# Attention with routed experts on one core: row loads, stack loads, masks and the expert chain in another order

## The chip, the cores and the metric

One core of one Trainium2 chip. The metric is the time of the device for one execution in microseconds, as the median of three timed runs; a fourth execution was profiled.

## The reference

The input is `x` of 4 batches x 1024 tokens x 256. Of each token the layer norm is taken, attention and a mixture of experts are computed from it, and their gated product is added to the input:

```python
xn = _layernorm(x, axis=-1)
s = _L0_attn_ref(xn, w_qkv, b_qkv, w_out, b_out)    # 16 heads of 16, causal softmax
g = _silu(_L0_ffn_ref(xn, w_gate_router, w_gate_proj, w_up_proj, w_down_proj))
x = x + s * g
```

The mixture has 8 experts with hidden size 96: a router scores them, the two best of a token are weighted by a softmax of their scores, and each computes `silu(gate) * up` and a down projection.

## The kernel before, in words

One program per engine is written out by hand, with semaphores between them; each engine works strictly in the order of its own program. Matrix operands are split in a high and a low part and multiplied in three products (`three`), so that float32 comes out.

The batches follow each other (`for b in range(B)`). Of each batch:

- **Projections.** TensorE transposes the tokens (`transpose_tokens`), multiplies them for values and router scores (`project_values`), ranks the chosen experts (`rank`) and makes queries and keys (`queries_keys`). ScalarE and VectorE copy and split these (`read_values`, `qk_high_part`, `qk_low_part`). VectorE finds each token's experts and its slot in a list of rows sorted by expert (`who_takes`, `where_placed`), GpSimd writes the tokens there by 16 indirect DMAs (`scatter`). In between runs the end of the batch before it: `to_tokens`, `normalise`, `to_features`, `project`, `gate`, `residual`.
- **Stacks.** Queries and keys are laid into a stack of 16 heads in four quarters (`quad`), by 12 DMAs of 128 KB on SP's queue each (`load_stack`); four DMAs add a row of shifts that keeps the exponentials in range (`load_shift`, after `mid_split`). Quarters 0 and 2 use stack 0, quarters 1 and 3 stack 1.
- **Chunks.** 36 chunks `c` (4 quarters of 9). Each makes two steps of scores `n = 2c, 2c + 1` (`scores`), their exponentials on ScalarE (`exponential`), the causal masks of diagonal blocks on GpSimd (`masks`), and two chunks later the product with the values (`weigh_values`, 8 or 16 matmuls on four column groups).
- **Experts.** The sorted rows make 23 tiles of 128. Tile `i` enters in chunk `i` and goes through four chunks: `rows_to_features(i)` (two transposes; ahead of them the tile's owner is read into a register, the `value_load` at L602), `gate_up(i)` one chunk later, `hidden_to_features(i)` two later, `down(i)` three later. ScalarE and VectorE do their part in the same chunks (`rows_high`, `rows_low`, `gate_tanh`, `gate_times_up`, `hidden_high`, `hidden_low`, `rows_out`). So the first 26 chunks hold experts and the last 10 attention alone. SP loads the rows (`load_rows`) and stores the results (`store_rows`).
- **Gathers.** From step `GATHER_AT` = 54 on, GpSimd gathers the experts' results by 16 indirect DMAs, one a step between its masks; VectorE combines them (`combine`), ScalarE takes a tanh (`out_tanh`), VectorE finishes the silu (`silu`). What doesn't fit in the chunks follows behind them.

The order of a chunk on TensorE is written in its chunk loop:

```python
if c < NTILES: rows_to_features(b, c)
if 0 <= c - 1 < NTILES: gate_up(b, c - 1)
scores(b, 2 * c)
if c < FFN_CHUNKS: scores(b, 2 * c + 1)
if 0 <= c - 2 < NTILES: hidden_to_features(b, c - 2)
if 0 <= c - 3 < NTILES: down(b, c - 3)
if c >= PV_LAG: weigh_values(b, c - PV_LAG)
```

Row transposes and hidden transposes share one bank of PSUM, gate/up and down another, so each waits until the other has been read (`xs_low`, `ht_low`, `hid_done`, `y_done`).

Of the kernel before, what the change touches and what calls it, by code (L numbers as in the profile page):

```python
# [33 lines left out]
NEG = -3.0e38  # L34

# [53 lines left out]

FFN_CHUNKS = NTILES + 3  # L90
GATHER_AT = 2 * (FFN_CHUNKS + 1)
SECONDS = 4
COMBINE_CHUNK = GATHER_AT // 2 + 3
TANH_AT = 2 * COMBINE_CHUNK + 2
TANHS = (BSTEPS - TANH_AT + 1) // 2
TOKENS_CHUNK = BCHUNKS - 5
NORM_CHUNK = 4


def masks_before(g):  # L100

    quad, chunk = divmod(g, NCHUNK)
    return 2 * (quad * MASKED + sum(map(bool, DIAGONALS[:chunk])))
# [7 lines left out]
def build(nc, x, w_qkv, b_qk, b_v, w_out, b_out, w_router, w_gu, w_down, head_of, out):  # L111
    ctx = ExitStack()
    with ctx:
# [18 lines left out]
        every = sb("every", [P, P], BF16)  # L132
        expert = sb("expert", [P, E])
# [43 lines left out]
        gap, gap_exp, prob = sb("gap", [P, NT]), sb("gap_exp", [P, NT]), sb("prob", [P, TOPK, NT])  # L177
# [3 lines left out]
        slot_f, slot = sb("slot_f", [P, TOPK, NT]), sb("slot", [P, TOPK, NT], I32)  # L181
# [68 lines left out]
        score_ready, exp_done, mask_done, pv_done, heads_done = (sem(n) for n in ("score_ready", "exp_done", "mask_done", "pv_done", "heads_done"))  # L250
# [58 lines left out]
        with nc.Block() as block:  # L309
            @block.sync  # L310
            def _(sp):
# [58 lines left out]
                for b in range(B):  # L370
                    sp.wait_ge(qk_low, NQK * (b + 1))
                    load_stack(b, 0)
                    sp.wait_ge(norms_ready, 3 * (b + 1))
                    load_stack(b, 1, (0,))
                    sp.wait_ge(mid_split, b + 1)
                    load_shift(0)
                    load_stack(b, 1, (1,))
                    load_shift(1)
                    if b:
                        store_results(b - 1)  # L380
# [4 lines left out]
                    sp.wait_ge(scattered, TOPK * NT * 16 * (b + 1))  # L385
                    for i in range(XS_BUFS):
                        load_rows(b, i)
                    if b + 1 < B:
                        sp.dma_start(tokens[:], x_v[b + 1]).then_inc(x_loaded, 16)
                    for c in range(1, BCHUNKS):  # L390
# [4 lines left out]
                        if c + XS_BUFS - 1 < NTILES:  # L395
                            load_rows(b, c + XS_BUFS - 1)
                        if 0 <= c - 4 < NTILES:
                            store_rows(b, c - 4)
                        if 1 <= quad and quad + 1 < NQ:
# [13 lines left out]
            def _(pool):  # L413
# [17 lines left out]
                nc.gpsimd.tensor_copy(before[:], flat)  # L431
# [49 lines left out]
                def masks(b, n):  # L481
                    columns = DIAGONALS[n // 2 % NCHUNK]
                    if not columns:
                        return
# [31 lines left out]
            def _(pe):  # L516
# [117 lines left out]
                def down(b, i):  # L634
# [3 lines left out]
                    elif i:  # L638
                        pe.wait_ge(y_done, NTILES * b + i)
# [711 lines left out]
```

## Time and profile before

| | us |
|---|---|
| median of three timed runs (782.42 to 784.01) | 783.27 |
| profiled execution, its own time | 778.06 |
| its span, first to last instruction | 776.2 |
| TensorE busy (78% of the span) | 608.4 |
| ScalarE busy (57%) | 441.8 |
| VectorE busy (49%) | 380.9 |
| GpSimd busy (33%) | 257.5 |
| mean granted clock of TensorE | 0.891 |

The busy time of an engine is the sum over stages in which it is not the same engine that limits, so a share of the span says little here; busy time by stage, timelines and waits say more. In the timeline a row gives the start, the duration, the engine, the line and what is written and read; a number in brackets is the idle time of the engine before it and who ended it. Durations of TensorE's matmuls are modelled and overlap, so their starts are what is read.

### The profile page before, as it was taken

The page shows a single profiled execution, that of the slowest core. Times are in us where ns is not written, and L with a number is a line of the kernel's source. Part 1 is how long each engine was busy: PE and PEld are TensorE (multiplying, and loading weights), DVE is VectorE, ACT ScalarE, POOL GpSimd, SP SyncE. Part 2 cuts the span into 40 slices and gives each one's busy share as a digit, 9 for nine tenths or more (in the row PEclk, how much of TensorE's full clock was granted, in tenths as well). Part 3 has the DMA queues.
Part 4 walks back from the last instruction along what each step waited for, and adds up shares of the span by engine and source line. Part 5 has one row for each costly group of instructions (what it writes and reads, how often), then busy time and mean ns, then how long its engine had stood idle before and what let it go on. Part 6 is the DMA issues. An engine that isn't in the chain of part 4 may idle for free.

```text
span 776.2 us, 14270 instructions
## 1 busy us (share of the span) xinstructions
PE 608.4 (78%) x4526; PEld 377.4 (49%) x4526; DVE 380.9 (49%) x1186; ACT 441.8 (57%) x776; POOL 257.5 (33%) x422
## 2 busy tenths in 40 slices
PE   1840999997883699998897199999888279999776
PEld 1730555553573355553486155554367245555235
DVE  6760356533674146552587035553377314444247
ACT  2440677778451477778553177777835047777741
POOL 5560121128274021216637011113827302121650
PEclk9975799999998599999799579999999759999969
DMA  9269336432249527442229924642326932744232
GB/s 304 101 144 151 95 93 128 106 85 80 84 116 155 170 69 136 99 112 64 88 70 170 180 83 101 128 104 67 94 69 143 139 104 69 144 104 100 64 101 70
DMA packets 61325, 87.02 MB, mean 112 GB/s; under 512 B 10290, under 2 KB 50356, under 8 KB 61108
## 3 DMA queue, kind: packets, MB, share of 16 engines
q1 hardware_dynamic: 55092, 69.12, 39.4%
q0 software_dynamic: 6144, 16.79, 8.2%
q8 instruction: 47, 0.77, 0.4%
q14 instruction: 42, 0.34, 0.2%
HBM read 32.26 MB, written 27.66 MB: 77 GB/s over the span
## 4 chain that ended last, share of the span: by engine, by line
PE 64%; DVE 9%; SPq 8%; POOL 7%; issue 6%; ACT 3%; DMA 2%; POOLq 0%; ACTq 0%
PE ps L718 16%; PE ps L703 11%; PE ps L271 11%; PE ps L272 7%; PE ps L273 7%; PE ps L609 5%; PE ps L632 3%; POOL ffn L478 2%; SPq L355 2%; POOL second L478 2%; POOL probs L490 2%; SPq L344 2%; SPq L343 2%; DMA xs<-xs_rows 1%; ACT probs L899 1%
## 5 line engine op out<-in xcount | busy, mean ns | idle before, releaser
L899 ACT ACTIVATE probs<-ps 128x1024 f32<-128x1024 f32 x288 | 288.6, 1023 | 45.3 <-PE ps L703 45.2
L490 POOL TENSOR_SCALAR_AFFINE_SELECT probs<-probs 128x256 f32<-128x256 f32 (+1 forms) x224 | 97.1, 449 | 388.7 <-ACT probs L899 387.9
L718 PE MATMUL ps<-probs,values 128*32 128x512 f32 (+3 forms) x1536 | 164.4, 525 | 27.1 <-POOL probs L490 27.1
L703 PE MATMUL ps<-q_stack,k_stack 50*128 50x512 f32 (+3 forms) x768 | 121.1, 408 | 2.7 <-ACT probs L899 2.6
L1127 DVE TENSOR_TENSOR xst_lo<-ps,xst_hi 128x256 fp32r<-128x256 f32 x92 | 39.1, 424 | 158.0 <-ACT xst_hi L852 157.0
L852 ACT ACTIVATE xst_hi<-ps 128x256 fp32r<-128x256 f32 x92 | 35.5, 385 | 124.5 <-PE ps L609 124.5
L609 PE MATMUL ps<-ident,xs 128*128 128x128 f32 x184 | 44.2, 325 | 74.3 <-DMA xs<-xs_rows 74.2
L609 PEld LDWEIGHTS ps<-ident,xs 128*128 128x128 f32 x184 | 19.9, 151 | 140.7 <-DMA xs<-xs_rows 75.3
L471 POOL DMA_INDIRECT xs_rows<-tokens,slot x64 | 63.8, 997 | 68.5 <-DVE slot L1051 50.2
L703 PEld LDWEIGHTS ps<-q_stack,k_stack 50*128 50x128 f32 x768 | 61.3, 196 | 49.6 <-ACT probs L899 30.8
L718 PEld LDWEIGHTS ps<-probs,values 128*32 128x32 f32 x1536 | 36.5, 112 | 64.3 <-issue 29.7
L1141 DVE TENSOR_TENSOR ht_lo<-ps,ht_hi 96x128 fp32r<-96x128 f32 x92 | 26.4, 287 | 82.0 <-ACT ht_hi L864 82.0
L271 PE MATMUL ps<-wgu_hi,xst_hi 128*128 x184 | 59.4, 323 | 0.0
L273 PE MATMUL ps<-wgu_hi,xst_lo 128*128 x184 | 53.2, 289 | 0.0
L272 PE MATMUL ps<-wgu_lo,xst_hi 128*128 x184 | 53.2, 289 | 0.0
L271 PE MATMUL ps<-wd_hi,ht_hi 96*128 x92 | 35.0, 380 | 14.7 <-DVE hidden L1137 10.1
L1147 DVE COPY y<-ps 128x256 f32<-128x256 f32 x92 | 37.8, 411 | 6.0 <-PE ps L273 5.8
L1184 DVE COPY heads<-ps 128x512 f32<-128x512 f32 x32 | 22.1, 691 | 37.7 <-PE ps L718 36.0
L271 PEld LDWEIGHTS ps<-wgu_hi,xst_hi 128*128 128x128 f32 x184 | 38.2, 208 | 3.5 <-issue 3.4
L831 ACT ACTIVATE qk_parts<-ps,bqk 128x512 fp32r<-128x512 f32 x32 | 21.6, 688 | 30.2 <-PE ps L273 22.3
L858 ACT ACTIVATE gate_half<-ps 128x96 f32<-128x96 f32 x92 | 23.1, 251 | 26.8 <-PE ps L273 26.4
L273 PEld LDWEIGHTS ps<-wgu_hi,xst_lo 128*128 128x128 f32 x184 | 38.1, 207 | 0.0
(164 smaller groups left out, 1109.0 us busy)
## 6 DMA issues: line engine op xcount, KB each, us to landing
q_stack<-qk_parts SPq DMA_DIRECT2D x96, 128.0 KB, 4.0
k_stack<-qk_parts SPq DMA_DIRECT2D x96, 128.0 KB, 4.0
xs<-xs_rows SPq DMA_DIRECT2D x92, 128.0 KB, 2.4
y_rows<-y SPq DMA_DIRECT2D x92, 128.0 KB, 1.7
tokens<-in_x SPq DMA_DIRECT2D x4, 1024.0 KB, 5.6
res<-in_x SPq DMA_DIRECT2D x4, 1024.0 KB, 5.3
out<-ffn SPq DMA_DIRECT2D x16, 256.0 KB, 3.0
xs_rows<-second SPq DMA_DIRECT2D x1, 2944.0 KB, 18.2
```

Source lines behind the costliest of these rows:

```text
L271: nc.tensor.matmul(o, wh, vh, start=first, stop=False)
L272: nc.tensor.matmul(o, wh, vl, start=False, stop=False)
L273: return nc.tensor.matmul(o, wl, vh, start=False, stop=last)
L471: nc.gpsimd.indirect_dma_start(out=xs_rows[:, :], out_offset=bass.IndirectOffsetOnAxis(ap=slot[:, k, t:t + 1], axis=0), in_=tokens[:, t, : ...
L490: last = nc.gpsimd.affine_select(out=diagonal, in_=diagonal, compare_op=ALU.is_ge, fill=0.0, base=0, pattern=[[0, diagonal.shape[1]], [1, ...
L609: last = nc.tensor.transpose(ps[:, ROWS_BANK, c * P:(c + 1) * P], xs[:, i % XS_BUFS, c * P:(c + 1) * P], ident[:])
L703: last = nc.tensor.matmul(ps[:, 2 * (n % 2) + side, col:col + q1 - q0], ks[at, p, j * P:(j + 1) * P], qs[at, p, q0:q1], start=True, stop=True)
L718: last = nc.tensor.matmul(ps[VW * h:VW * (h + 1), 4 + q0 // CH, q0 % CH:q0 % CH + q1 - q0], values[:, j, quad * QUAD + h, :], prob_slot(2 ...
L852: nc.scalar.activation(xst_hi[:, i % 2].rearrange("p c t -> p (c t)"), ps[:, ROWS_BANK, 0:D], ACT.Copy).then_inc(xs_high, 1)
L899: nc.scalar.activation(prob_slot(n), ps[:, 2 * (n % 2):2 * (n % 2) + 2, :], ACT.Exp).then_inc(exp_done, 1)
L1127: nc.vector.tensor_tensor(xst_lo[:, i % 2].rearrange("p c t -> p (c t)"), ps[:, ROWS_BANK, 0:D], xst_hi[:, i % 2].rearrange("p c t -> p (c ...
L1147: nc.vector.tensor_copy(y[:, i % 2], ps[:, GATE_BANK, 0:D]).then_inc(y_done, 1)
```

## The change

It moves work; what is computed stays, apart from the form of some masks.

- **SP, head of a batch.** The first four row loads stand ahead of the shift from the second batch on (behind it in the first). The second stack is loaded in chunks 1 to 6 of the first quarter, its shift in chunk 7, and the results of the batch before are stored in chunk 8.
- **Experts later in the first batch.** `ffn_start(0) = 2`: tile `i` enters in chunk `i + 2`; gathers, combinations and tanh shift with it.
- **Chunk order.** TensorE: down, row transposes, both scores, gate and up, hidden transpose, value products. ScalarE: the first exponential ahead of the gate's tanh. VectorE: `rows_out` first.
- **Masks.** Those of the last quarter go to VectorE: the minimum of the probabilities with a constant (`keep`) that is 3e38 on and above the diagonal and 0 below. GpSimd then only gathers there.
- **End of a batch.** Combinations and `silu` that don't fit in the chunks stand behind `where_placed` of the next batch, and their tanh behind its fourth query/key copy. `prob` and `slot` are kept for two batches. The next batch's token transposes begin a chunk earlier, `read_heads` a chunk later.

TensorE, in the loop of chunks. Before, between the scores and the next row transposes:

```order
L703 MATMUL ps<-q_stack,k_stack 128x512 x4
L632 MATMUL ps<-ident,hidden 96x128
L271 ISA
L271 MATMUL ps<-wd_hi,ht_hi 128x256
L272 REGISTER_ALU
L272 MATMUL ps<-wd_lo,ht_hi 128x256
L273 MATMUL ps<-wd_hi,ht_lo 128x256
L718 MATMUL ps<-probs,values 32x512 x4
L602 TENSOR_LOAD owner
L602 ISA x2
L609 MATMUL ps<-ident,xs 128x128 x2
```

Now, from one hidden transpose to the scores of the next chunk:

```order
L677 MATMUL ps<-ident,hidden 96x128
L766 MATMUL ps<-probs,values 32x512 x4
L297 ISA
L297 MATMUL ps<-wd_hi,ht_hi 128x256
L298 REGISTER_ALU
L298 MATMUL ps<-wd_lo,ht_hi 128x256
L299 MATMUL ps<-wd_hi,ht_lo 128x256
L647 TENSOR_LOAD owner
L647 ISA x2
L654 MATMUL ps<-ident,xs 128x128 x2
L748 MATMUL ps<-q_stack,k_stack 128x512 x4
```

The value products stood between the down products (`wd_hi`, `wd_lo`) and the register load of `owner`; now they stand ahead of down, and the load comes straight behind it.

SP, head of the second batch. Before, from the result stores on (the shift rows stand ahead of them, and the four `max_shift` rows are skipped by the branch):

```order
L360 DMA out<-ffn 128x2x256 x4
L382 TENSOR_LOAD exact
L382 ISA x2
L383 COMPARE_AND_BRANCH
L367 DMA q_stack<-max_shift_high 1x16x128
L367 DMA q_stack<-max_shift_low 1x16x128
L367 DMA q_stack<-max_shift_high 1x16x128
L367 DMA q_stack<-max_shift_low 1x16x128
L383 UNCONDITIONAL_BRANCH
L330 DMA xs<-xs_rows 128x256 x4
L389 DMA tokens<-in_x 128x8x256
```

Now, from the end of the first stack on:

```order
L370 DMA k_stack<-qk_parts 16x2x1024
L356 DMA xs<-xs_rows 128x256 x4
L381 DMA q_stack<-shift_high 1x16x128
L381 DMA q_stack<-shift_low 1x16x128
L381 DMA q_stack<-shift_high 1x16x128
L381 DMA q_stack<-shift_low 1x16x128
L406 TENSOR_LOAD exact
L406 ISA x2
L407 COMPARE_AND_BRANCH
```

The four row loads `xs<-xs_rows` moved from behind the branch to ahead of the first shift; the second stack, its shift and the stores of `out` have left this place.

VectorE, projections ahead of the third batch. Before, behind the slots:

```order
L1051 CAST slot<-slot_f 128x16
L1190 RECIPROCAL attn_sum<-ps 128x16
L1192 TENSOR_TENSOR attn<-ps,attn_sum 128x256
L1190 RECIPROCAL attn_sum<-ps 128x16
L1192 TENSOR_TENSOR attn<-ps,attn_sum 128x256
L1064 SCALAR_TENSOR_TENSOR qk_parts<-ps,bqk,qk_parts 128x512 x4
L1055 TENSOR_TENSOR ended<-tile_nof,tiles_b 1x161
```

Now:

```order
L1108 CAST slot<-slot_f 128x16
L1208 TENSOR_SCALAR ffn<-ffn,prob 128x256
L1210 SCALAR_TENSOR_TENSOR ffn<-second,prob,ffn 128x256
L1208 TENSOR_SCALAR ffn<-ffn,prob 128x256
L1210 SCALAR_TENSOR_TENSOR ffn<-second,prob,ffn 128x256
L1215 SCALAR_TENSOR_TENSOR ffn<-act_out,ffn 128x256 x4
L1258 RECIPROCAL attn_sum<-ps 128x16
L1260 TENSOR_TENSOR attn<-ps,attn_sum 128x256
L1258 RECIPROCAL attn_sum<-ps 128x16
L1260 TENSOR_TENSOR attn<-ps,attn_sum 128x256
L1121 SCALAR_TENSOR_TENSOR qk_parts<-ps,bqk,qk_parts 128x512 x4
L1112 TENSOR_TENSOR ended<-tile_nof,tiles_b 1x161
```

Two combinations and four `silu` (the form with `act_out`) came in ahead of `normalise(2)`; ahead of the second batch it is four and six.

The diff, cut to its core:

```diff
+def ffn_start(b):
+    return 2 if b == 0 else 0
+def gather_at(b):
+    return 2 * (FFN_CHUNKS + ffn_start(b) + 1)
...
-TOKENS_CHUNK = BCHUNKS - 5
+TOKENS_CHUNK = BCHUNKS - 6
+MASKS_OFF = 3 * STEPS
...
                     load_stack(b, 0)
-                    sp.wait_ge(norms_ready, 3 * (b + 1))
-                    load_stack(b, 1, (0,))
+                    if b:
+                        sp.wait_ge(scattered, TOPK * NT * 16 * (b + 1))
+                        for i in range(XS_BUFS):
+                            load_rows(b, i)
                     sp.wait_ge(mid_split, b + 1)
                     load_shift(0)
-                    load_stack(b, 1, (1,))
-                    load_shift(1)
-                    if b:
-                        store_results(b - 1)
...
-                    sp.wait_ge(scattered, TOPK * NT * 16 * (b + 1))
-                    for i in range(XS_BUFS):
-                        load_rows(b, i)
+                    if b == 0:
+                        sp.wait_ge(scattered, TOPK * NT * 16)
+                        for i in range(XS_BUFS):
+                            load_rows(b, i)
...
+                        if quad == 0:
+                            if chunk <= SIDES * PAIRS:
+                                side, n = divmod(chunk - 1, PAIRS)
+                                load_stack(b, 1, (side,), (n,))
+                            if chunk == SIDES * PAIRS + 1:
+                                load_shift(1)
+                            if chunk == SIDES * PAIRS + 2 and b:
+                                store_results(b - 1)
...
 # GpSimd: masks
-                    if not columns:
+                    if not columns or n >= MASKS_OFF:
                         return
...
 # TensorE: chunk loop
-                        if c < NTILES:
-                            rows_to_features(b, c)
-                        if 0 <= c - 1 < NTILES:
-                            gate_up(b, c - 1)
+                        i = c - ffn_start(b)
+                        if 0 <= i - 3 < NTILES:
+                            down(b, i - 3)
+                        if 0 <= i < NTILES:
+                            rows_to_features(b, i)
                         scores(b, 2 * c)
-                        if c < FFN_CHUNKS:
+                        if 0 <= i < FFN_CHUNKS:
                             scores(b, 2 * c + 1)
-                        if 0 <= c - 2 < NTILES:
-                            hidden_to_features(b, c - 2)
-                        if 0 <= c - 3 < NTILES:
-                            down(b, c - 3)
+                        if 0 <= i - 1 < NTILES:
+                            gate_up(b, i - 1)
+                        if 0 <= i - 2 < NTILES:
+                            hidden_to_features(b, i - 2)
                         if c >= PV_LAG:
                             weigh_values(b, c - PV_LAG)
...
 # ScalarE
                         if n == QKF - 1:
+                            if b:
+                                for t in range(tanhs(b - 1), NT):
+                                    out_tanh(b - 1, t)
                             square(b, 0, 0)
...
-                        if 0 <= c - 1 < NTILES:
-                            gate_tanh(b, c - 1)
                         exponential(b, 2 * c)
+                        if 0 <= i - 1 < NTILES:
+                            gate_tanh(b, i - 1)
...
 # VectorE
+                def late_masks(b, n):
+                    columns = DIAGONALS[n // 2 % NCHUNK]
+                    if not columns or n < MASKS_OFF:
+                        return
+                    dve.wait_ge(exp_done, BSTEPS * b + n + 1)
+                    for col in columns:
+                        block = prob_slot(n)[:, :, col:col + P]
+                        last = nc.vector.tensor_tensor(block, block, keep[:].unsqueeze(1).to_broadcast([P, SIDES, P]), ALU.min)
+                    last.then_inc(late_mask_done, 1)
...
+                        late_masks(b, 2 * c - 2)
+                        late_masks(b, 2 * c - 1)
...
                     if b + 1 < B:
                         where_placed(b + 1)
+                    for t in range(combines, NT):
+                        combine(b, t)
+                    for t in range(silus, NT):
+                        silu(b, t)
                     normalise(b, 2)
```

## Rows read from the trace of the kernel before

**Rows 1.** Busy time by stage: PE, PEld, DVE, ACT, POOL, clock, DMA, GB/s.
```profile
83.00:170.00 87.00, 84.06 (x646) 48.80 (x648) 45.14 (x151) 64.28 (x116) 14.94 (x35) 0.97 0.43 98
170.60:198.00 27.40, 20.39 (x176) 8.41 (x172) 10.23 (x20) 22.61 (x30) 21.20 (x31) 1.00 0.26 74
```

**Rows 2.** Timeline of chunks 7 and 8 of batch three: start, us, engine, line.
```profile
469.37 0.27 PE L273 MATMUL ps<-wgu_hi,xst_lo 128*128 x1
...
469.58 0.84 PE L703 MATMUL ps<-q_stack,k_stack 50*128 50x128 f32 x8
...
470.17 1.02 ACT L899 ACTIVATE probs<-ps 128x1024 f32<-128x1024 f32 x1 [0.24 <-PE ps L703]
470.26 0.25 DVE L1137 TENSOR_TENSOR hidden<-gate_half,ps 128x96 f32<-128x96 f32 x1
...
470.35 0.31 PE L632 MATMUL ps<-ident,hidden 128*96 128x128 f32 x1
...
470.76 0.38 PE L271 MATMUL ps<-wd_hi,ht_hi 96*128 x1
...
471.30 1.07 PE L718 MATMUL ps<-probs,values 128*32 128x256 f32 x16
471.39 0.29 DVE L1141 TENSOR_TENSOR ht_lo<-ps,ht_hi 96x128 fp32r<-96x128 f32 x1 [0.88 <-ACT ht_hi L864]
...
471.60 0.41 DVE L1147 COPY y<-ps 128x256 f32<-128x256 f32 x1
...
472.31 0.44 PE L609 MATMUL ps<-ident,xs 128*128 128x128 f32 x2
...
472.50 0.34 PE L271 MATMUL ps<-wgu_hi,xst_hi 128*128 x1
...
473.12 0.27 PE L273 MATMUL ps<-wgu_hi,xst_lo 128*128 x1
```

**Rows 3.** Register load, ns min/median/max, all and a long one; row transposes behind it.
```profile
L602 PEldq TENSOR_LOAD <-owner x92: 295/301/621, 72.3 to 706.9; - x92
...
L602 PEldq TENSOR_LOAD <-owner x1: 607/607/607, 478.8 to 478.8; - x1
...
479.87 0.41 PE L609 MATMUL ps<-ident,xs 128*128 128x128 f32 x2
```

**Rows 4.** Timeline at two batch starts; last, landing of the second batch's shift rows.
```profile
55.71 0.27 DVE L1123 SCALAR_TENSOR_TENSOR shift_low<-ps,shift_high 128x128 fp32r<-128x128 f32 x1
...
56.71 0.59 SPq L344 DMA_DIRECT2D k_stack<-qk_parts  x1
...
77.86 0.69 PE L609 MATMUL ps<-ident,xs 128*128 128x128 f32 x2 [22.57 <-DMA xs<-xs_rows]
...
243.39 0.54 SPq L355 DMA_DIRECT2D q_stack<-shift_high  x1
...
259.31 0.69 PE L609 MATMUL ps<-ident,xs 128*128 128x128 f32 x2 [16.96 <-DMA xs<-xs_rows]
...
DMA to landing us min/median/max: 4.4/4.7/5.6
```

**Rows 5.** Attention-only stretch of batch one, then TensorE's waits for masks, whole span.
```profile
176.52 3.77 ACT L899 ACTIVATE probs<-ps 128x1024 f32<-128x1024 f32 x4 [0.17 <-PE ps L703]
...
198.54 3.48 PE L718 MATMUL ps<-probs,values 128*32 128x128 f32 x24 [2.73 <-POOL probs L490]
...
204.78 0.75 ACT L870 ACTIVATE act_out<-ffn 128x256 f32<-128x256 f32 x2 [5.25 <-DVE ffn L1158]
...
PE ps L718 <- POOL probs L490: 27.1, 12, 4.1
```

**Rows 6.** Timeline of the second batch's queries and keys, ScalarE and TensorE.
```profile
217.21 0.69 ACT L831 ACTIVATE qk_parts<-ps,bqk 128x512 fp32r<-128x512 f32 x1 [0.70 <-PE ps L273]
...
218.67 0.48 PE L271 MATMUL ps<-xt_hi,wqkv_hi 128*128 128x512 f32 x1
```

**Rows 7.** VectorE's product of 128x256 in place: ns min/median/max, all of them.
```profile
L1151 DVE TENSOR_SCALAR ffn<-ffn,prob x32: 342/352/886, 179.7 to 754.4; 128x256 f32<-128x256 f32 x32
```

More of the change, by code:

```diff
@@ L90, with combine_chunk, tanh_chunk, tanhs @@
 FFN_CHUNKS = NTILES + 3
-GATHER_AT = 2 * (FFN_CHUNKS + 1)
 SECONDS = 4
-COMBINE_CHUNK = GATHER_AT // 2 + 3
-TANH_AT = 2 * COMBINE_CHUNK + 2
-TANHS = (BSTEPS - TANH_AT + 1) // 2
-TOKENS_CHUNK = BCHUNKS - 5
+TOKENS_CHUNK = BCHUNKS - 6
 NORM_CHUNK = 4
-def masks_before(g):
-    quad, chunk = divmod(g, NCHUNK)
-    return 2 * (quad * MASKED + sum(map(bool, DIAGONALS[:chunk])))
+MASKS_OFF = 3 * STEPS
[3 more added lines that the diff above has]
+    return 2 * (FFN_CHUNKS + ffn_start(b) + 1)
+def combine_chunk(b):
+    return gather_at(b) // 2 + 3
+def tanh_chunk(b):
+    return combine_chunk(b) + 1
+def tanhs(b):
+    return max(0, BCHUNKS - tanh_chunk(b))
+def masks_before(g, late):
+    b, c = divmod(g, BCHUNKS)
+    quad, chunk = divmod(c, NCHUNK)
+    here = sum(map(bool, DIAGONALS[:chunk]))
+    quads = 1 if late else NQ - 1
+    inside = here if late and quad == NQ - 1 else 0 if late else min(quad, quads) * MASKED + (here if quad < quads else 0)
+    return 2 * (b * quads * MASKED + inside)
 def loads_of(i, quads):
@@ L430, in _ @@
                 pool.wait_ge(const_made, 5)
-                nc.gpsimd.tensor_copy(before[:], flat)
+                nc.gpsimd.tensor_copy(before[:], flat).then_inc(const_made, 1)
+                pool.wait_ge(const_made, 6)
+                nc.gpsimd.memset(flat, BIG).then_inc(const_made, 1)
+                pool.wait_ge(const_made, 7)
+                nc.gpsimd.affine_select(out=flat, in_=flat, compare_op=ALU.is_ge, fill=0.0, base=0,
+                                        pattern=[[1, P]], channel_multiplier=-1).then_inc(const_made, 1)
+                pool.wait_ge(const_made, 8)
+                nc.gpsimd.tensor_copy(keep[:], flat)
                 for e in range(E):
@@ L507, in _ @@
                                 pool.wait_ge(results_out, NT // 2 * 16 * b)
-                        if 0 <= n - GATHER_AT < TOPK * NT:
-                            gather(b, *divmod(n - GATHER_AT, TOPK))
+                        if 0 <= n - gather_at(b) < TOPK * NT:
+                            gather(b, *divmod(n - gather_at(b), TOPK))
+                    for k in range(BSTEPS - gather_at(b), TOPK * NT):
+                        gather(b, *divmod(k, TOPK))
                     if b + 1 < B:
@@ L784, in _ @@
                             transpose_tokens(b + 1, c - TOKENS_CHUNK)
-                        if c >= FFN_CHUNKS:
+                        if not 0 <= i < FFN_CHUNKS:
                             scores(b, 2 * c + 1)
@@ L815, in tokens_high @@
                     act.wait_ge(xt_ready, NC * KD * b + n + 1)
+                    if b and n == 0:
+                        for i in (NTILES - 2, NTILES - 1):
+                            act.wait_ge(y_stored[i % 2], turns(b - 1, i, 2))
                     nc.scalar.activation(xt_hi[:, c, half * CH:(half + 1) * CH], ps[:, 6 + n % 2, :], ACT.Copy).then_inc(xt_high, 1)
@@ L1275, in _ @@
+                        if 0 <= i < NTILES:
+                            rows_low(b, i)
+                        if 0 <= i - 1 < NTILES:
+                            gate_times_up(b, i - 1)
+                        if 0 <= i - 2 < NTILES:
+                            hidden_low(b, i - 2)
                         if b + 1 < B and c >= NORM_CHUNK:
                             layer_norm_piece(b + 1, c - NORM_CHUNK)
+                        if chunk in (1, 2) and quad:
+                            read_heads(b, quad - 1, chunk - 1)
@@ L1287, in _ @@
+                    silus = max(0, BCHUNKS - combine_chunk(b) - 2)
                     for half in range(NC):
                         read_heads(b, NQ - 1, half)
-                    for t in range(combines, NT):
-                        combine(b, t)
-                    for t in range(silus, NT):
-                        silu(b, t)
                     if b + 1 < B:
```

101 lines of the change are left out of this document (53 added, 48 removed).

## The prediction, made before the change was run

> **What bounds the kernel now.** I read the windows by stage first: of a batch's four stages (expert chunks, attention-only chunks, projections, waiting for the next batch) each has another limit. In the expert chunks TensorE is busy 84.06 of 87.00 us at a mean granted clock of 0.97; in the attention-only stretch behind them it is busy 20.39 of 27.40 and ScalarE 22.61 [rows 1]. So the first stage is TensorE's, the second should be ScalarE's.
>
> Then the timeline of one steady expert chunk [rows 2]. From the last gate/up product of a tile (469.37) to that of the next (473.12) it takes 3.75 us: 0.21 to the scores, 0.77 for the scores, 0.41 from the hidden transpose to the down products, 0.54 for these, 1.01 for the value products, 0.19 for the row transposes, 0.62 for gate and up. The 0.41 holds a wait: VectorE ends `hidden` at 470.51 and down starts 0.25 later, at 470.76.
>
> Next, TensorE's own sequencer. Each `rows_to_features` reads a tile's owner into a register, 0.301 us, 92 times [rows 3]. Today it stands behind the value products, where the array has 1.01 us of queued work, and costs nothing. Once it took 0.607: rows started 1.07 after it began, so with 0.30 they can start 0.77 after it.
>
> Last, the batch starts and the end of a batch. TensorE is idle 22.57 us before the first batch's first chunk and 16.96 before the second's, both until `xs` lands [rows 4]; starts three and four repeat the second. In the attention-only stretch value products wait for GpSimd's masks 27.1 us in 12 waits, since gathers of about a microsecond stand between the masks; and ScalarE waits 5.25 us for a late combination before it reads the next batch's values [rows 5].
>
> **The change, part by part.**
>
> *First start.* The split of the shift is done at 55.98; the first stack's twelve loads are issued by 57.30 [rows 4]. Now four shift rows follow at once, at some 0.63 each, the last issued at 59.3. A shift row landed 4.4 to 5.6 us after issue with a queue ahead of it; the stack is ahead of this one, so I take 4.7: the first scores at 64.0 against 77.86, -13.9. That experts start two chunks later is worth nothing by itself: two attention-only chunks go from the end of the batch to its head. They cover the row loads, which are issued behind the shift; without them the landing of `xs` would show again.
>
> *Later starts, three times.* Before: split done, first shift row issued at 243.39, TensorE at 259.31, 15.9 later; in between SP issues the shift, half a stack, a second shift, the result stores, a register load and the rows. Now rows lie ahead, the other loads behind: four issues end at about 245.9, the last begins at 245.3. Its landing with an empty queue has no row; between 2.1 (what a row load takes ahead of 259.31) and 5.6 I take 3.0, nearest to the empty case: 248.3, -11.0. The second stack's 14 loads and two shift rows, and the stores, go into chunks 1 to 8, two or three issues of 0.6 in a chunk of some 4: hidden, unless the stack is late for chunk 9.
>
> *What it costs in the projections.* The late combinations and `silu` leave ScalarE's way to the values: of its 5.25 us, TensorE gets some 1.2 back. But they now stand on VectorE ahead of `normalise(2)`, and their tanh on ScalarE behind the fourth query/key copy, which ends at 217.90; the fifth query/key product, at 218.67, needs VectorE's `qk_low` behind them [rows 6]. Three tanh and silu in turn take about 1.6 (to 219.5), two normalisations 1.3, the first `qk_low` 0.7, the release 0.2: 221.7, +3.0. Net per later start -11.0 - 1.2 + 3.0 = -9.2; three: -27.6.
>
> *Attention-only stretch, four times.* Four exponentials take 3.77 and 0.17 of idle [rows 5], 0.985 each. Fifteen from 176.52, four token copies and five tanh (some 3.5) end at 194.8; a mask, its release and the last value products 1.7: 196.5, against 202.0 (198.54 + 3.48): -5.5. The whole GpSimd wait, 27.1 for four, bounds it from above; four times 5.5 is 22; I take -24, as the last batch has no token copies. The 16 masks per batch cost VectorE 0.342 to 0.886 each, by its nearest form of the same size [rows 7]; I take 0.35, as most of that row: 5.6 on top of 10.23 busy, hidden under ScalarE's 22. The gathers lose the masks between them and end earlier.
>
> *Expert chunk, 80 times* (tiles 3 to 22 of four batches: those with down ahead of a row transpose). Now hidden transposes and value products follow gate and up, so the array could begin down at 0.21 + 0.1 + 1.01 = 1.32 after the last gate/up product. But down now heads the chunk and needs `ht_lo` of the tile, which VectorE makes behind `hidden`: 1.14 (470.51 - 469.37) + 0.21 (471.39 to 471.60) + 0.25 of release = 1.60. And the sequencer has waited there, so nothing is queued: the register load comes behind three products of 0.54 and shows. From down to the row transposes it takes 0.77 to 0.81 instead of 0.54; I take 0.80. Sum: 1.60 + 0.80 + 0.19 + 0.77 + 0.62 = 3.98, +0.23 a chunk, +18.4. Ends: with neither wait 0.21 + 0.1 + 1.01 + 0.54 + 0.19 + 0.77 + 0.62 = 3.44, -25; with `ht_lo` at its full 0.29 and the load at 0.607, +0.6, +48.
>
> Here a rule of the Trainium skill bears on the load: "Runtime: NRT & Kernel Launch", section "Instruction fetch mechanics", puts a register load at about 200 ns per register. The trace disagrees, 0.301 [rows 3]; by the page each of the 80 chunks would be 0.1 shorter, and the sum 8 lower (an estimate).
>
> **Sum.** -13.9 - 27.6 - 24 + 18.4 = -47.1. The profiled execution took 778.06, so 731; the median of the three timed runs is 783.27, 5.2 above it, and I forecast against that: **736**. A difference under 0.2% (1.6 us) could not be told from none.
>
> **Rivals.**
>
> *The chunk gets no longer* (0.20). If the sequencer keeps ahead of the array, the chunk stays at 3.75 and the sum is 18.4 lower: 718; at the 3.44 end 693. For it: TensorE's matmuls are queued well ahead today. Against: a queue needs a sequencer that isn't held by a wait.
>
> *VectorE becomes the bound of the stretch* (0.13). GpSimd now gathers without a break where VectorE masks. The longest of 32 products of this size took 0.886 [rows 7]; at that, 16 masks are 14.2, with 10.23 and slower combinations some 27 against ScalarE's 22: +5 a stretch, +20: 756. For it: the spread of that row. Against: its median is 0.352. The Trainium skill, "SBUF — State Buffer", section "Who interferes with whom", says that a VectorE instruction with two SBUF inputs and a GpSimd instruction that reads SBUF exclude each other; a mask has two. By that rule the masks would stretch as in this rival; the median of rows 7 speaks against it, for an instruction with one large input.
>
> *Rows still set the later starts* (0.04). SP now waits for the scatter ahead of the shift. If the scatter landed after the split, the gain of the later starts would go: 736 + 27.6 = 764. No row read here shows the scatter's landing.
>
> *Slower: the exponential stands in the gate's way* (0.05). On ScalarE the chunk's first exponential now precedes the gate's tanh. It starts 0.59 after the scores do (469.58, 470.17) and takes 1.02 [rows 2]: free at 1.61. Gate and up end 0.77 + 0.62 + 0.27 = 1.66 after the same point, so it fits by 0.05. If the scores or the row copy ahead slip, every slip goes through tanh, `hidden`, `ht_lo` into down. A whole exponential costs 80 x 1.02 = 82: 818. It decides from 47.1 / 80 = 0.59 a chunk over the forecast.
>
> **Numbers.** Forecast 0.58, own range 722 to 750; the rivals as given. 0.95 of the chance lies well under 783, so faster 0.95, same 0.01, slower 0.04 (the last rival, less its mild forms). The range leaves out the slower case and the 693 end, and takes in 756 and most of the uncertainty of the chunk: 710 to 760.
>
> **What would show it.** First scores of batch one near 64, no `xs` wait there or later; later starts some 48 us after the end of the last value products, not 57; exponentials in the stretch back to back, with no product waiting for a mask; the chunk at 3.98, with TensorE idle ahead of down until `ht_lo` and ahead of the row transposes for the register load; a stall of some 3 us ahead of the fifth query/key product. I am wrong if the chunk stays at 3.75 or passes 4.2, or if the stretch is still over 25 us.

## The result, and the profile after

The changed kernel takes **763.39 us** (median of four, 762.08 to 764.16) against 783.21 (782.42 to 784.01) for the kernel before: ratio 0.9745, 95% interval 0.9728 to 0.9762. It is faster, by 20 us and not by the 47 of the forecast, and 763 lies above the range. The profiled execution took 762.08 with a span of 760.3 (before 776.2).

The two spans part into stages that meet without a gap. Their bounds are the first scores or row transposes of a batch, the first exponential of chunk 26, and the end of the last value product, read from the timelines. In batch one of the changed kernel the experts begin and end two chunks later, so its stage of experts has two attention-only chunks at its head and leaves the last expert products to the stretch. Differences are taken before rounding.

| stage, all batches | before, us | after, us | difference | forecast |
|---|---|---|---|---|
| to the first start | 77.9 | 65.6 | -12.3 | -13.9 |
| start to chunk 26 (the experts) | 376.3 | 410.0 | +33.6 | +18.4 |
| chunk 26 to the last value product | 125.2 | 107.4 | -17.8 | -24.0 |
| last value product to the next start, three | 173.5 | 150.8 | -22.7 | -27.6 |
| end of the last batch | 23.3 | 26.5 | +3.2 | 0 |
| sum | 776.2 | 760.3 | -15.9 | -47.1 |

Every stage of the sum went the way it was said to and came out worse than forecast; the end of the last batch was not in the sum. Half of the miss of 31 us is the stage with the experts. (Between the medians the miss is 27: the profiled execution of before lay 5 below its median, that of the changed kernel 1.)

Busy time by stage of the changed kernel, in the columns of [rows 1]; the first window is an expert stage of the same length, the second the stretch of batch one:

```profile
79.00:166.00 87.00, 77.69 (x609) 44.34 (x605) 42.56 (x146) 57.50 (x105) 14.62 (x34) 1.00 0.42 103
166.20:193.20 27.00, 24.15 (x199) 9.45 (x197) 14.71 (x35) 21.73 (x28) 16.32 (x18) 0.94 0.28 81
```

TensorE was busy 84.06 of 87 us among the experts, and is now busy 77.69: it waits inside each chunk. A chunk of batch three, timeline of TensorE with one row of VectorE, answers to [rows 2]:

```profile
456.21 0.28 PE L299 MATMUL ps<-wgu_hi,xst_lo 128*128 x1
...
456.53 1.07 PE L766 MATMUL ps<-probs,values 128*32 128x256 f32 x16
...
457.27 0.28 DVE L1198 TENSOR_TENSOR ht_lo<-ps,ht_hi 96x128 fp32r<-96x128 f32 x1
...
457.69 0.38 PE L297 MATMUL ps<-wd_hi,ht_hi 96*128 x1
...
458.59 0.41 PE L654 MATMUL ps<-ident,xs 128*128 128x128 f32 x2 [0.28 <-issue]
458.93 0.73 PE L748 MATMUL ps<-q_stack,k_stack 50*128 50x512 f32 x4
459.59 0.35 PE L297 MATMUL ps<-wgu_hi,xst_hi 128*128 x1
...
460.23 0.28 PE L299 MATMUL ps<-wgu_hi,xst_lo 128*128 x1
```

From last gate/up product to last gate/up product 4.02 us: 1.48 to down, 0.90 from there to the row transposes, 0.34, 0.66 and 0.64. The row transposes wait 0.28 "for issue", which is TensorE's sequencer loading the owner: the load starts at 457.83 and takes 0.31, and the register work behind it (`FUSED_REGOPS`) another 0.15. That is the steady chunk, 4.01 in most places; but in batch two chunks 8 to 14 take 4.1 to 4.7. The register loads of batch two, all of the run first, then chunks 3 to 7, 8 to 14 and 15 to 22 (ns min/median/max, first to last start):

```profile
L647 PEldq TENSOR_LOAD <-owner x92: 296/304/950, 68.4 to 694.4; - x92
...
L647 PEldq TENSOR_LOAD <-owner x5: 298/298/313, 255.4 to 272.7; - x5
L647 PEldq TENSOR_LOAD <-owner x7: 324/525/950, 276.8 to 302.7; - x7
L647 PEldq TENSOR_LOAD <-owner x8: 296/298/309, 306.9 to 335.1; - x8
```

In the middle the load takes 0.525 in the median and once 0.95, and around the two longest the chunk is longer by just that: 4.66 instead of 4.01 from one down to the next around the load of 0.950, 4.34 around one of 0.637. Over four batches the loads take 5.8 us more than 0.30 each.

The starts (start, us, engine; TensorE's idle time in brackets), answering to [rows 4]:

```profile
65.61 1.22 PE L748 MATMUL ps<-q_stack,k_stack 50*128 50x512 f32 x4 [9.48 <-DMA q_stack<-shift_low]
...
239.98 0.54 SPq L381 DMA_DIRECT2D q_stack<-shift_high  x1
...
244.77 0.69 PE L654 MATMUL ps<-ident,xs 128*128 128x128 f32 x2 [5.84 <-issue]
```

From the first shift issue to TensorE it is 4.79 instead of 15.92, and nothing waits for `xs` any more. What eats part of it stands in the projections, where VectorE and TensorE of the second batch answer to [rows 6]:

```profile
210.23 0.76 DVE L1215 SCALAR_TENSOR_TENSOR ffn<-act_out,ffn 128x256 f32<-128x256 f32 x2 [0.20 <-ACT act_out L922]
210.91 0.25 DVE L1258 RECIPROCAL attn_sum<-ps 128x16 f32<-128x16 f32 x1
...
211.67 1.97 PE L619 MATMUL ps<-ident,heads 128*128 128x128 f32 x8 [3.54 <-DVE attn L1260]
213.29 0.78 PE L297 MATMUL ps<-xt_hi,wqkv_hi 128*128 128x512 f32 x1
...
207.00:211.50 4.50, 1.13 (x10) 0.80 (x8) 4.02 (x11) 3.46 (x8) 3.58 (x4) 0.85 0.33 111
211.50:217.00 5.50, 5.33 (x17) 4.56 (x18) 5.33 (x15) 1.61 (x2) 4.16 (x5) 0.51 0.28 96
```

The last `silu` ends at 210.99 and only then `normalise(2)` runs, for which the transposes of the heads wait 3.54. The fifth query/key product starts 11.82 behind the first (before: 7.30), and behind the idle stretch the granted clock is 0.51, the 1.2 GHz level, so that the following products start 0.43 apart instead of 0.23.

Last, the end of the stretch of batch one, answering to [rows 5], VectorE and TensorE:

```profile
187.66 0.42 DVE L1215 SCALAR_TENSOR_TENSOR ffn<-act_out,ffn 128x256 f32<-128x256 f32 x1
188.00 1.42 DVE L1246 TENSOR_TENSOR probs<-probs,keep 128x256 f32<-128x256 f32 x4
...
189.56 3.67 PE L766 MATMUL ps<-probs,values 128*32 128x128 f32 x24 [1.55 <-DVE probs L1246]
...
189.50:193.20 3.70, 3.64 (x25) 0.91 (x25) 2.36 (x6) 0.08 (x1) 2.79 (x4) 0.54 0.31 84
...
L1246 DVE TENSOR_TENSOR probs<-probs,keep x64: 410/419/471, 170.8 to 731.3; 128x256 f32<-128x256 f32 x64
```

The masks of chunk 34 stand behind a combination and a `silu` in VectorE's program; TensorE is idle for 1.55, and its last 24 products take 3.67 at a granted clock of 0.54. In the other batches the profile puts the wait at this place (1.75, 1.75 and 2.76) down to an exponential, but there too these products start 0.14 to 0.15 behind the end of the masks of chunk 34 (in batch two 371.82 and 371.68), so the masks hold them in all four.

### The profile page after: what moved, and what is told of

Its sections match the earlier page's. It is cut to its first block, busy times and chain, and to the rows that moved or that the text cites. A ratio compares the mean times of both kernels' runs of the same rounds, so it can differ in the third digit from the quotient of the medians.

```text
span 760.3 us, 14262 instructions
## 1 busy us (share of the span) xinstructions
PE 622.2 (82%) x4526; PEld 376.9 (50%) x4526; DVE 396.8 (52%) x1250; ACT 440.8 (58%) x776; POOL 238.1 (31%) x369
## 4 chain that ended last, share of the span: by engine, by line
PE 64%; DVE 13%; issue 9%; ACT 8%; DMA 3%; SPq 2%; POOL 1%; ACTq 0%; POOLq 0%
PE ps L766 15%; PE ps L297 13%; PE ps L748 11%; PE ps L298 7%; PE ps L299 7%; PE ps L654 5%; ACT probs L954 5%; DMA q_stack<-shift_low 1%; PE ps L677 1%; DVE qk_parts L1121 1%; DVE attn L1260 1%; SPq L381 1%; DVE products L1130 1%; DMA second<-y_rows,slot 1%; PE ps L628 1%
## 5 line engine op out<-in xcount | busy, mean ns | idle before, releaser
L954 ACT ACTIVATE probs<-ps 128x1024 f32<-128x1024 f32 x288 | 289.5, 1028 | 30.3 <-PE ps L748 25.7
L533 POOL TENSOR_SCALAR_AFFINE_SELECT probs<-probs 128x256 f32<-128x256 f32 (+1 forms) x168 | 71.4, 439 | 372.6 <-ACT probs L954 372.3
L766 PE MATMUL ps<-probs,values 128*32 128x512 f32 (+3 forms) x1536 | 162.1, 520 | 11.1 <-ACT probs L954 6.3
L748 PE MATMUL ps<-q_stack,k_stack 50*128 50x512 f32 (+3 forms) x768 | 123.2, 408 | 14.5 <-DMA q_stack<-shift_low 9.5
L514 POOL DMA_INDIRECT xs_rows<-tokens,slot x64 | 66.4, 1038 | 65.5 <-DVE slot L1108 47.2
L654 PE MATMUL ps<-ident,xs 128*128 128x128 f32 x184 | 41.1, 308 | 45.3 <-issue 45.3
L1190 DVE SCALAR_TENSOR_TENSOR gate_half<-gate_half,ps 128x96 f32<-128x96 f32 x92 | 23.4, 254 | 97.6 <-ACT gate_half L910 97.6
L297 PEld LDWEIGHTS ps<-wd_hi,ht_hi 96*128 96x128 f32 x92 | 17.5, 190 | 81.5 <-issue 81.5
L299 PE MATMUL ps<-wgu_hi,xst_lo 128*128 x184 | 52.3, 284 | 0.0
L297 PEld LDWEIGHTS ps<-wgu_hi,xst_hi 128*128 128x128 f32 x184 | 36.2, 197 | 27.4 <-issue 24.5
L883 ACT ACTIVATE qk_parts<-ps,bqk 128x512 fp32r<-128x512 f32 x32 | 21.6, 687 | 39.0 <-PE ps L299 31.1
L521 POOL DMA_INDIRECT ffn<-y_rows,slot x32 | 32.7, 1021 | 13.9 <-issue 8.3
## 6 DMA issues: line engine op xcount, KB each, us to landing
xs_rows<-second SPq DMA_DIRECT2D x1, 2944.0 KB, 17.8
```

The lines of the kernel that those rows point to most:

```text
L297: nc.tensor.matmul(o, wh, vh, start=first, stop=False)
L299: return nc.tensor.matmul(o, wl, vh, start=False, stop=last)
L514: nc.gpsimd.indirect_dma_start(out=xs_rows[:, :], out_offset=bass.IndirectOffsetOnAxis(ap=slot[:, b % 2, k, t:t + 1], axis=0), in_=tokens[ ...
L533: last = nc.gpsimd.affine_select(out=diagonal, in_=diagonal, compare_op=ALU.is_ge, fill=0.0, base=0, pattern=[[0, diagonal.shape[1]], [1, ...
L654: last = nc.tensor.transpose(ps[:, ROWS_BANK, c * P:(c + 1) * P], xs[:, i % XS_BUFS, c * P:(c + 1) * P], ident[:])
L748: last = nc.tensor.matmul(ps[:, 2 * (n % 2) + side, col:col + q1 - q0], ks[at, p, j * P:(j + 1) * P], qs[at, p, q0:q1], start=True, stop=True)
```

## The experiments

Each ran beside the kernel before, whose median in these runs was 783.3 to 784.0. "Stretch" is chunk 26 to the last value product. The diffs are cut; a loop or a test stands in one line with its statement.

**Theory and rivals.** Theory: the chunk costs more than forecast because the register load stands bare between down and the row transposes, and is longer while SP moves stacks; the starts, the masks and the late combinations act as their stages show. Rivals: another wait would take the load's place; the spread loads of SP slow the chunks whatever their order.

**e1: the load ahead of down.** `load_owner` is the `value_load` with the waits ahead of it, taken out of `rows_to_features`.

```diff
+                        if 0 <= i < NTILES:
+                            load_owner(b, i)
                         if 0 <= i - 3 < NTILES:
                             down(b, i - 3)
```

> The owner's register load is moved ahead of down at the head of a chunk; nothing else differs from the changed kernel (763.4 us). Theory 1 (the load is exposed): in the changed kernel the row transposes start 0.89 us behind the first down product where three products of 0.54 stand between, so 0.35 x 80 = 28 us come back, and the chunks in which the load took 0.51 to 0.95 instead of 0.30 (5.8 us over four batches) lose that excess as well: chunk 3.66, time 727 to 735. Rival (another wait takes its place): what really holds the head of the chunk is ht_lo or the row copy, the load only hides in it; the chunk stays at 3.9 to 4.0 and only the stretched loads are gained: 755 to 760.

Measured: 727.94 us, ratio 0.9271 (0.9211 to 0.9330). TensorE in a chunk of batch three, and all register loads:

```profile
446.35 0.28 PE L299 MATMUL ps<-wgu_hi,xst_lo 128*128 x1
...
447.83 0.39 PE L297 MATMUL ps<-wd_hi,ht_hi 96*128 x1
...
448.30 0.38 PE L656 MATMUL ps<-ident,xs 128*128 128x128 f32 x2
448.61 0.73 PE L750 MATMUL ps<-q_stack,k_stack 50*128 50x512 f32 x4
...
449.91 0.27 PE L299 MATMUL ps<-wgu_hi,xst_lo 128*128 x1
...
L647 PEldq TENSOR_LOAD <-owner x92: 297/308/817, 70.1 to 660.2; - x92
```

Down to row transposes is 0.47 instead of 0.90, the chunk 3.56, shorter than the 3.75 of the kernel before. Loads of up to 0.817 still occur and hardly show, as they lie beside the value products: the chunk around the 0.817 took 3.74. The theory holds, the rival falls.

**e2: the old chunk order.** The three loops of a chunk, and the waits that belong to their order, as before; for TensorE:

```diff
-                        if 0 <= i - 3 < NTILES: down(b, i - 3)
                         if 0 <= i < NTILES: rows_to_features(b, i)
+                        if 0 <= i - 1 < NTILES: gate_up(b, i - 1)
                         scores(b, 2 * c)
...
-                        if 0 <= i - 1 < NTILES: gate_up(b, i - 1)
                         if 0 <= i - 2 < NTILES: hidden_to_features(b, i - 2)
+                        if 0 <= i - 3 < NTILES: down(b, i - 3)
```

> The chunk order of TensorE, ScalarE and VectorE is that of the kernel before; everything else of the change stays. Theory 1 (the chunk order costs the loss): the steady chunk goes from 4.01 back to 3.74 (0.27 x 80 = 22 us) and the stretched register loads (5.8 us) hide behind value products again: 733 to 738. Rival 2 (the loads that were spread over the chunks cost it): the second stack's loads and the stores, now in chunks 1 to 8, slow the chunks whatever their order; the stage of experts stays long and the time at 750 to 763.

Measured: 730.57, ratio 0.9330 (0.9263 to 0.9396), a little more gain than expected. The chunk is 3.74 again, with SP's loads in chunks 1 to 8: they are not what slows the chunks. As written, the new order cost the change some 33 us.

**e3: the late combinations where they were.**

```diff
                         read_heads(b, NQ - 1, half)
+                    for t in range(combines, NT): combine(b, t)
+                    for t in range(silus, NT): silu(b, t)
...
                         where_placed(b + 1)
-                    for t in range(combines, NT): combine(b, t)
-                    for t in range(silus, NT): silu(b, t)
```

> The late combinations, their tanh and silu go back to where they stood, ahead of the router's choice and of the value reads. Theory: they are what holds the fifth query/key product (+6.2, +4.4 and +3.0 us in the three starts, low clock behind it included) and +3.2 at the end of the last batch; ScalarE's value reads wait 1.1 longer three times: -13.5 - 3.2 + 3.3 = -13.4, 750. Rival (the stall is qk_low's own order): the fifth product waits for VectorE's normalise and qk_low anyway, and the time stays within 760 to 763.

Measured: 758.42, ratio 0.9691 (0.9635 to 0.9746): 5 us, not 13. The stall is gone: from the first query/key product to what starts behind the eighth it is 12.9 in all three starts, as before, against 19.1, 17.3 and 15.9 in the changed kernel. But ScalarE's value reads wait:

```profile
197.22 0.75 ACT L922 ACTIVATE act_out<-ffn 128x256 f32<-128x256 f32 x2 [6.55 <-DVE ffn L1211]
...
198.84 0.16 ACT L873 ACTIVATE logits<-ps 128x8 f32<-128x8 f32 x1
```

The first query/key product starts 13.40 behind the last value product instead of 8.24 in this batch (four combinations are left there, as its experts begin two chunks later), and 1.0 and 1.7 later in the other two. So the stall is caused as said; the place it was moved from costs most of it too.

**e4: the last masks on GpSimd again.** `MASKS_OFF = BSTEPS`.

> The masks of the last quarter go back to GpSimd, between its gathers. Theory: the attention-only stretch is 4.5 us a batch shorter (27.1 against 31.3 from chunk 26's first exponential to the last value product) because of them: waits for GpSimd's masks come back, +14 to +18: 777 to 781. Rival (VectorE's masks are only another wait): the stretch is short because combinations no longer stand in the way and the gathers end in the same time; the time stays at 760 to 766.

Measured: 782.14, ratio 0.9978 (0.9951 to 1.0005). The stretch is 29.8 to 31.8, and TensorE waits for GpSimd's masks as in [rows 5] (us in total, times, longest):

```profile
PE ps L766 <- POOL probs L533: 22.3, 10, 4.1
```

So the masks on VectorE are worth 19 us in the changed kernel; without them it gains nothing clear of noise.

**e5: SP's order alone**, in the kernel before (row loads ahead of the shift, second stack, its shift and the stores in chunks 1 to 8):

```diff
                     load_stack(b, 0)
...
-                    load_stack(b, 1, (0,))
+                    if b:
...
+                        for i in range(XS_BUFS): load_rows(b, i)
...
                     load_shift(0)
-                    load_stack(b, 1, (1,))
-                    load_shift(1)
-                    if b: store_results(b - 1)
...
```

> The kernel before with SP's new order alone: row loads ahead of the shift, second stack, its shift and the stores in chunks 1 to 8. Theory (the starts stand by themselves): the later starts give 11.1 each as in the changed kernel (15.9 to 4.8 from the first shift issue to the first row transposes), 33 for three; the first start, with its rows behind the shift, some 11 to 12; chunks stay at 3.74, the stretch at 31: 783 - 45 = 736 to 742. Rival (the spread loads cost what the starts give): with the second stack and the stores in the chunks, chunks 1 to 9 get slower by the waits for the stack and the loads: 750 or more.

Measured: 735.74, ratio 0.9403 (0.9342 to 0.9464): **less time than the whole change takes** (763.39), and a little less than was expected. The first scores of the later batches come 47.1 to 47.3 behind the last value product, against 57.9 to 58.8; those of the first stand behind these row transposes:

```profile
65.51 0.68 PE L617 MATMUL ps<-ident,xs 128*128 128x128 f32 x2 [10.25 <-DMA xs<-xs_rows]
```

**e6: the first batch's experts from its first chunk on.** `ffn_start(b)` returns 0.

> The changed kernel with the experts of the first batch from its first chunk on, as in the later ones. Theory (the two attention-only chunks cover the row loads, which are issued behind the shift): TensorE waits for xs at the first chunk, some 2 to 4 us; the gathers of this batch come two chunks earlier and two combinations fewer are left for the projections, -2: 762 to 766. Rival (nothing to cover, the rows land with the shift): only the second part stays: 760 to 762.

Measured: 765.18, ratio 0.9753 (0.9696 to 0.9811), which its interval can't tell from the changed kernel. In the trace the wait for `xs` is there:

```profile
66.60 0.68 PE L654 MATMUL ps<-ident,xs 128*128 128x128 f32 x2 [10.36 <-DMA xs<-xs_rows]
```

The first scores come at 67.21, 1.6 later than 65.61; but e1 and e2, which keep the two chunks, have them at 67.27 and 67.09, as their shift was issued later. Behind the last shift row's issue it is 6.92, against 4.8 to 6.1 in the traces that keep the two chunks. So they cover some 1 to 2 us, which the time of a whole run does not tell from none.

**e7: the owners in another partition.** `owner[96:97]` in place of `owner[0:1]`, and so for what makes it.

> The changed kernel with the tile owners in partition 96 of the SBUF instead of partition 0. In the changed kernel the register load takes 0.51 to 0.65 in chunks 9 to 14, in which SP loads the third quarter's stack out of partitions 0 to 63, and 0.30 in chunks 1 to 6 and 18 to 23, in which it reads partitions 64 to 127. Theory (the load collides with transfers out of its own partitions): the long loads move to chunks 1 to 6 and 18 to 23, chunks 9 to 14 go back to 0.30; time 761 to 768. Rival (any traffic of that time does it): the long loads stay in chunks 8 to 14, time 763.

Measured: 765.41, ratio 0.9770 (0.9714 to 0.9826). Register loads of batch two in chunks 4 to 7, 9 to 14, and 18 and 19:

```profile
L647 PEldq TENSOR_LOAD <-owner x4: 300/410/572, 261.4 to 274.1; - x4
L647 PEldq TENSOR_LOAD <-owner x6: 297/299/311, 282.8 to 303.2; - x6
L647 PEldq TENSOR_LOAD <-owner x2: 507/508/509, 319.3 to 323.5; - x2
```

Chunks 9 to 14 are back at 0.30, and long loads appear in chunks 5, 6, 18 and 19, in which SP reads the other half of the partitions. Over all batches, loads of more than 0.40 were 20 of 24 in chunks 9 to 14 with the owners in partition 0, and 1 of 24 in partition 96; in chunks 1 to 6 and 18 to 23 none of 44, and 19 of 44. So where the long loads lie depends on the owners' partition; that it is the stack's transfers that make them fits, and is not shown by itself. Not every chunk expected has one (20 to 23 have none here). In batches two and four chunk 8, with its stores of `out`, is long with either partition (0.950 and 0.932, 0.879 and 0.802). And in e1, with the load at another place in the chunk, chunks 4, 5 and 16 have loads of up to 0.529 though the owners lie in partition 0. The finer rule stays open.

**e8: e1, with the late combinations woven in.** Combinations ahead of the router's choice, one tanh behind each value read, one `silu` behind each choice:

```diff
                         for t in range(NT):
                             best_experts(b + 1, t)
+                            if silus + t < NT: silu(b, silus + t)
...
                             read_values(b + 1, t)
+                            if tanhs(b) + t < NT: out_tanh(b, tanhs(b) + t)
```

> The register load ahead of down as in e1_load, and the late combinations ahead of the router's choice, with their tanh and silu one by one between the value reads and the choices (in the last batch all of them ahead of normalise). Theory: of e1_load's 727.9 the 7.6 of span that e3_comb gained come off, and some 3 more, as ScalarE's value reads no longer wait for all of them: 716 to 720. Rival (values are read at ScalarE's pace, 1.0 instead of 0.72 a token): 724 to 728.

Measured: 714.74, ratio 0.9124 (0.9070 to 0.9178), a little less than was expected. The first scores of the later batches come 49.5, 47.5 and 47.6 behind the last value product; in e1 it was 52.3, 50.9 and 50.7.

**e9: e8, with the last masks first.**

```diff
-    return max(0, BCHUNKS - tanh_chunk(b))
+    return max(0, BCHUNKS - 1 - tanh_chunk(b))
...
-                        if 0 <= c - combine_chunk(b) < NT:
+                        if 0 <= c - combine_chunk(b) < NT and c < BCHUNKS - 2:
                             combine(b, c - combine_chunk(b))
...
+                    read_heads(b, NQ - 1, 0)
+                    for t in range(combines, combines + 2): combine(b, t)
+                    for t in range(silus, tanhs(b)): silu(b, t)
+                    read_heads(b, NQ - 1, 1)
```

> e8_best with no combination, tanh or silu in the last two chunks (35 still has none, 34 a tanh), so that VectorE has the masks of chunks 34 and 35 ahead of everything; two combinations stand between the two copies of the heads instead, the others as in e8_best. Theory (the stretch missed its forecast because the last masks stand behind combine and silu on VectorE): from chunk 26's first exponential to the last value product 25.6 to 26.2 instead of 27.3, four times -1.2 to -1.6, and the work that is moved costs at most 1 a batch in the projections: 709 to 713. Rival (the last value products wait for exponentials and run at the low clock whatever VectorE does): the stretch stays at 27.0 to 27.3 and the moved work costs some: 714 to 718.

Measured: **708.85**, ratio 0.9062 (0.9001 to 0.9123). Its interval overlaps that of e8, so the step from e8 is read from the stages. The stretch is 24.8 to 24.9 in three batches and 22.6 in the last (e8: 26.8 to 27.4 and 25.7), more than was expected of it. TensorE, and the last four us by window:

```profile
181.36 1.07 PE L768 MATMUL ps<-probs,values 128*32 128x128 f32 x16 [0.44 <-ACT probs L955]
182.81 1.07 PE L768 MATMUL ps<-probs,values 128*32 128x512 f32 x8 [0.37 <-DVE probs L1249]
...
180.00:184.00 4.00, 2.99 (x31) 0.98 (x28) 3.37 (x10) 2.20 (x3) 1.01 (x1) 1.00 0.23 66
```

With gaps of 0.44 and 0.37 in place of 1.55, the granted clock stays at 1.00 (2.4 GHz), and each chunk's last products take 1.07 instead of some 1.84. Against the changed kernel, in batch one the masks of chunk 34 end 1.1 earlier behind chunk 26's first exponential (22.1 for 23.3), and from the first of the last 24 products to the end it is 2.51 instead of 3.67. A tanh left the last chunks of ScalarE as well: its last exponential ends 0.3 earlier in batch one (23.1 for 23.4) and 1.6 earlier in the last batch, so there a part of the gain may be ScalarE's. Part of the gain is given back: the moved work makes the end of the last batch 3.5 longer than in e8, and the first of the later starts 2.9.

## Why the forecast missed

- **First start: the mechanism right, 1.6 short.** The last shift row was issued at 60.17 (forecast 59.3), and the scores came 5.44 behind it (4.7 for its landing alone).
- **Later starts: the order on SP right, the cost in the projections mis-sized.** From the first shift issue to the row transposes that open the batch 11.1, 11.1 and 11.8 were gained (forecast 11.0), and 1.1, 1.0 and 1.1 at the value reads (1.2). The size of the first was in part luck: the 3.0 taken for the landing of the last shift row was 1.89 of landing (241.82 to 243.71) and 1.06 from there to the row transposes, which the forecast did not count. The stall ahead of the fifth product was put at 3.0 each; that product came 4.5, 2.9 and 2.9 later. So two of the three sizes were met, though the working had left something out: it counted three tanh and `silu` and no combinations (some 0.8 each in the same queue), where five tanh, six `silu` and four combinations were left in the first case, and three, four and two in the others. Left out for all was what follows: TensorE's idle time is followed by products at the 1.2 GHz level in two of the starts, another 1.7 and 1.5, which makes 6.2, 4.4 and 2.9 in all.
- **The end of the last batch was not in the sum at all.** The late combinations stand ahead of `normalise(2)` there as well: +3.2.
- **Attention-only stretch, -17.8 for -24: the exponentials right, what follows them wrong.** In batch one the last exponential ends 23.4 behind chunk 26's first; the forecast had 194.8, 23.65 behind the 171.15 at which that one starts in the trace of before. "A mask, its release and the last value products 1.7" took 3.7: the last masks wait behind a combination and `silu`, and 24 products run at a clock of 0.54. I took VectorE's share of busy time as enough to hide the masks and did not ask what stands ahead of them in its program. e9 shows it: with the masks first the stretch of batch one takes 24.8, against the 25.35 (196.5 less 171.15) of the forecast.
- **Expert chunk: the step that failed most, +33.6 for +18.4.** The steady chunk was 4.01 for 3.98, its parts 1.48 to down (1.60), 0.90 to the row transposes (0.80), 0.34 to the scores (0.19). The 0.90 is 0.14 from the first down product to the start of the load and 0.76 from there to the row transposes; the forecast had the second (0.77) and little of the first. Against 3.74 that makes 0.27 a chunk, 21.6 for the 80. But the 80 chunks, from a batch's first down product to its twenty-first, took 330.0 for 298.4: +31.6. The sum went wrong at its constant: the load, taken at its median of 0.30, gives 5.8 more where it is long, which shows as soon as nothing covers it. The outlier of 0.607 [rows 3] was priced as an end of the range and then set aside, where the question was which traffic makes it. The other 4.2 is spread: several chunks of 4.05 to 4.13 without a long load, 4.07 to 4.39 for the first of each later batch, and 3.70 for 3.74 in batch one of before. Outside the 80 the stage adds 2.0, counted at nothing: the first four chunks of the later batches, three of them at the 1.2 GHz level in both kernels, take 1.0 to 2.0 more a batch, and those of batch one, where the experts begin later, 4.3 less.
- **The bare load was seen, and priced too low.** The forecast had the load "come behind three products and show", at 0.80 for 0.54, 0.26 a chunk or 21 us. e1 prices it, long loads included, at 35 us, more than the whole gain of 20; with the load out of the way the new order is shorter than the old, 3.56 for 3.74. The rule of the Trainium skill, "Runtime: NRT & Kernel Launch", section "Instruction fetch mechanics" (about 200 ns per register), speaks for a smaller loss. The trace disagrees for this load, which reads a tile of the kernel, with 0.296 at least and 0.950 at most.
- **The rivals.** VectorE as the bound did not come: the 64 masks took 0.410 to 0.471. By the rule of the Trainium skill, "SBUF — State Buffer", section "Who interferes with whom", a mask would stretch beside a GpSimd instruction that reads SBUF; beside GpSimd's work here, most of it gathers, none did: 48 masks that ran beside it took 0.419 in the median, the 16 others 0.418. Rows did not set the starts; that this rival's 764 is nearly the measured time is chance, as nothing waits for `xs` there and the later starts are 22.7 shorter. The exponential did not hold the gate, but by little: the chunk shown above has its exponential end at 456.42 and its last gate/up product at 456.49, and in most chunks of the trace only 0.01 to 0.07 lies between the two. The chunk that gets no longer came only with the load moved (e1).

## What to carry to other kernels

A register load in an engine's program is a wait like any other: put it where the engine still has queued work, ahead of the semaphore wait that empties the queue. When work moves to an engine with spare time, look at what stands ahead of it in that engine's order, and at what the idle time of TensorE does to the clock of the products behind it. A change of several parts deserves a run of each part: SP's new order alone gave 48 us, the whole change 20.

## What the hardware showed that was not expected

The register load of TensorE took 0.30 us or about 0.52, up to 0.95 in the changed kernel and 1.14 in e7, and which of them it was depended on the partition that it reads: with the owners in partition 0, most loads of chunks 9 to 14 were long (SP loads a stack out of partitions 0 to 63 there); with partition 96, these had 0.299 in the median, and chunks 18 and 19 0.508 (batch two). And in batch one a gap of 1.55 us ahead of the last value products went with a granted clock of 0.54 behind it; in e9 gaps of 0.44 and 0.37 went with 1.00.
